# Moving the last but one batch's output stages into the last batch's slots

### Which function is being tuned?

```python
# x: 16 batches of 512 tokens x 256; 16 heads of 16
def reference(x, wq, bq, wk, bk, wv, bv, wo, bo, rhs):
    q, k, v = heads(layernorm(x) @ w + b for each of wq, wk, wv)
    q, k = rope(q, k)
    attn = softmax(q @ k.T * 16 ** -0.5)
    x = x + (attn @ v) @ wo + bo
    h = layernorm(x)
    s = max(absmax over a row of h, 1e-12) / 127
    r = max(absmax over a column of rhs, 1e-12) / 127
    return x + (round(h / s) @ round(rhs / r)) * s * r
```

### Which lines change?

Numbers in the table are offsets from the batch's first slot; 16 is the last batch's slot 0. For the last but one batch, the second half's reciprocal, its write to DRAM and its spreading move from slots 7, 8 and 9 of the last batch to 5, 5 and 6, y's scaling from slot 10 to 9, wo's four units from slots 12 and 13 to 10 and 11, LayerNorm's three steps from slots 12 to 14 to slots 10 to 12, and the quantisation, the transposes and the ffn products from the tail into slots 13, 14 and 15. The final addition of that batch moves up in VectorE's tail. In the same tail the last batch's second LayerNorm shift moves ahead of its first half's rounding.

```diff
-NEXT_TO_LAST = {SCALE_Y: 26, LOAD_RES: 12, ADD_BO: 15, LN2_REUSE: 27, LN2_FIRST: 28, LN2_SECOND: 29, LN2_APPLY: 30}
-NEXT_TO_LAST_WO = [(28, A), (28, E), (29, A), (29, E)]
+NEXT_TO_LAST = {RECIP[1]: 21, PUT[1]: 21, SPREAD[1]: 22, SCALE_Y: 25, LOAD_RES: 12, ADD_BO: 15, LN2_REUSE: 25,
+                LN2_FIRST: 26, LN2_SECOND: 27, LN2_APPLY: 28, QUANT_MAX: 29, QUANT_ROUND: 29}
+NEXT_TO_LAST_UNITS = {("wo", 0): (26, A), ("wo", 1): (26, C), ("wo", 2): (27, A), ("wo", 3): (27, C),
+                      ("xqT", 0): (30, E), ("ffn", 0): (31, A), ("ffn", 1): (31, E)}
...
# POOL's tail
-            rows = ffn_rows(LAST - 1)
-            pool.wait_ge(quant_step, 3 * LAST)
-            for n in range(TT):
-                last = nc.gpsimd.tensor_scalar(rows[:, n, :], rows[:, n, :], f_inv[:, n:n + 1], ROUND, ALU.mult, ALU.add)
-            last.then_inc(f_rounded, 1)
-            pool.wait_ge(f_rounded, LAST)
-            nc.gpsimd.tensor_scalar(xq[:, :, :], rows[:, :, :], 1.0, -ROUND, ALU.mult, ALU.add).then_inc(xq_done, 1)
...
# ACT's tail: its copy of the last but one batch's xqT is left out
...
# DVE's tail
             invert_last(2, 0, 0, TT)
-            quant_scale(LAST - 1)
+            dve.wait_ge(shared_free, filled("ffn", 1, LAST - 1))
+            nc.vector.tensor_tensor(ffn_rows(LAST - 1)[:, :, :], residual(LAST - 1)[:, :, :], ffn_rows(LAST - 1)[:, :, :],
+                                    ALU.add).then_inc(next_final, 1)
...
             add_last(1)
-            quantise_last(0)
+            max_last(0)
             shift_last(1)
-            move_next_ffn(0)
-            move_next_ffn(1)
-            quantise_last(1)
-            dve.wait_ge(next_ffn_moved, 2)
-            nc.vector.tensor_tensor(ffn_rows(LAST - 1)[:, :, :], residual(LAST - 1)[:, :, :], ffn_rows(LAST - 1)[:, :, :],
-                                    ALU.add).then_inc(next_final, 1)
+            round_last(0)
+            max_last(1)
+            round_last(1)
             finish_last(0)
             finish_last(1)
...
# PE's tail
-            pe.wait_ge(xq_done, LAST)
             pe.wait_ge(shared_free, len(ORDER))
-            (8 transposes into shared, then 8 products with rhs_q into scores[0])
```

More of the change, by code:

```diff
@@ L91, in unit_table @@
             slot = place(b, offset)
-            if b == LAST - 1 and name == "wo":
-                offset, pos = NEXT_TO_LAST_WO[n]
+            if b == LAST - 1 and (name, n) in NEXT_TO_LAST_UNITS:
+                offset, pos = NEXT_TO_LAST_UNITS[name, n]
                 slot = 16 * b + offset
@@ L314, in build @@
         last_final = sem("last_final")
[L315 to L318, removed]
         next_final = sem("next_final")
@@ L708, in _ @@
                 last.then_inc(last_applied, 1)
[L709 to L715, removed]
             for half, bank in enumerate((y_acc, shared)):
                 act.wait_ge(last_xq_turned, half + 1)
-                act.wait_ge(next_ffn, 2)
+                act.wait_ge(shared_full, filled("ffn", 1, LAST - 1))
                 nc.scalar.copy(xqT[:, :, half * 2 * P:(half + 1) * 2 * P],
@@ L990, in _ @@
             scale_last(3, 1, 2, TT)
[L992 to L998, removed]
             def add_last(half):
@@ L1021, in shift_last, with max_last @@
                                                in1=last_rstd[:, two], op0=ALU.mult, op1=ALU.mult).then_inc(last_ln, 1)
-            def quantise_last(half):
+            def max_last(half):
                 two = slice(2 * half, 2 * half + 2)
@@ L1030, in quantise_last, with round_last @@
                 nc.vector.reciprocal(last_inv[:, two], last_scale[:, two]).then_inc(last_quant, 1)
+            def round_last(half):
+                two = slice(2 * half, 2 * half + 2)
                 dve.wait_ge(last_quant, 3 * half + 3)
@@ L1036, in quantise_last @@
                 if half == 0:
-                    dve.wait_ge(next_xq_turned, 1)
+                    dve.wait_ge(shared_full, filled("xqT", 0, LAST - 1))
                 nc.vector.tensor_scalar(xq[:, two, :], f[:, two, :], ROUND, None, ALU.subtract).then_inc(last_xq, 1)
```

### What did one profiled run look like?

One profiled execution on the slowest core, in us unless ns is written; L12 is line 12 of the kernel. 1 busy time (PEld: TensorE's weight loads), 2 busy tenths in 40 slices (PEclk: granted clock), 3 DMA queues, 4 the chain that ended last, 5 costly groups with the idle time before them and its releaser, 6 DMA issues.

```text
span 1095.1 us, 16576 instructions
## 1 busy us (share of the span) xinstructions
PE 1044.6 (95%) x5694; PEld 451.7 (41%) x5694; DVE 856.3 (78%) x1204; ACT 753.1 (69%) x1442; POOL 605.9 (55%) x648
## 2 busy tenths in 40 slices
PE   7579999999999999999999999999999999998986
PEld 5233333444444444444444444444444444432333
DVE  6596767788788878878887878788887888788756
ACT  2157777777677777777777777777777777776661
POOL 2271444739285574829567582947658293853141
PEclk9689999999999999999999999999999999999998
DMA  4312042323324243332324322341433233243011
GB/s 140 112 60 77 12 137 60 109 68 107 100 69 124 75 117 62 107 96 82 117 68 131 83 84 86 97 120 51 136 79 98 72 107 88 57 130 89 21 50 39
DMA packets 95078, 96.24 MB, mean 88 GB/s; under 512 B 15251, under 2 KB 90899, under 8 KB 94995
## 3 DMA queue, kind: packets, MB, share of 16 engines
q1 hardware_dynamic: 91682, 92.31, 29.4%
q10 hardware_dynamic: 3312, 2.89, 0.9%
HBM read 27.00 MB, written 8.88 MB: 33 GB/s over the span
## 4 chain that ended last, share of the span: by engine, by line
PE 88%; DVE 5%; DMA 2%; POOL 2%; ACT 1%; issue 1%; SPq 1%; DVEq 0%; POOLq 0%; ACTq 0%
PE y_acc L1197 22%; PE scoresT L1164 20%; PE scores L1179 19%; PE shared L1148 11%; PE shared L1139 10%; PE shared L1109 2%; DVE rowmax L872 1%; PE shared L1105 1%; PE shared L1132 1%; DMA yT<-recips 1%; PE scores L1252 1%; DMA xn<-in_L_attn_x_dram 1%; PE scores L1085 0%; ACT parts L585 0%; POOL xn L470 0%
## 5 line engine op out<-in xcount | busy, mean ns | idle before, releaser
L872 DVE TENSOR_REDUCE rowmax<-scores 128x2 f32<-128x1024 f32 x512 | 616.0, 1218 | 151.4 <-PE scores L1179 149.1
L640 ACT ACTIVATE probs<-scoresT 128x512 f32<-128x512 f32 x1024 | 595.8, 603 | 150.9 <-PE scoresT L1164 135.4
L1164 PE MATMUL scoresT<-q_stack,k_stack 98*128 98x512 bf16 x1024 | 389.3, 383 | 10.2 <-ACT probs L640 5.3
L1179 PE MATMUL scores<-k_stack,q_stack 96*128 96x512 bf16 x1024 | 307.9, 382 | 7.3 <-DVE rowmax L872 7.3
L1197 PE MATMUL y_acc<-probs,v_ones 128*17 128x512 f32 x2016 | 266.1, 600 | 0.0
L1164 PEld LDWEIGHTS scoresT<-q_stack,k_stack 98*128 98x128 bf16 x1024 | 98.4, 97 | 212.7 <-ACT probs L640 141.7
L1179 PEld LDWEIGHTS scores<-k_stack,q_stack 96*128 96x128 bf16 x1024 | 98.8, 99 | 113.2 <-DVE rowmax L872 18.0
L523 POOL TENSOR_TENSOR f<-x,f 128x1024 f32<-128x1024 f32 x14 | 33.4, 2386 | 154.6 <-DVE f L855 154.6
L624 ACT ACTIVATE qk<-shared,bqk 128x256 f32<-128x256 f32 x120 | 57.2, 477 | 76.7 <-PE shared L1139 76.7
L509 POOL TENSOR_SCALAR f<-f,f_inv 128x256 f32<-128x256 f32 x56 | 25.9, 482 | 119.4 <-DVE f_inv L940 119.4
L533 POOL TENSOR_TENSOR parts<-qk,cos_sb 128x512 f32<-128x512 f32 x30 | 50.2, 1673 | 54.5 <-ACT qk L624 54.5
(11 more groups left out here) (161 smaller groups left out, 951.7 us busy)
## 6 DMA issues: line engine op xcount, KB each, us to landing
q_stack<-parts SPq DMA_DIRECT2D x192, 128.0 KB
k_stack<-parts SPq DMA_DIRECT2D x186, 128.0 KB
xn<-in_L_attn_x_dram SPq DMA_DIRECT2D x16, 512.0 KB, 4.1
y_raw<-y_quad SPq DMA_DIRECT2D x120, 64.0 KB
yT<-recips SPq DMA_DIRECT2D x30, 256.0 KB
x<-in_L_attn_x_dram SPq DMA_DIRECT2D x15, 512.0 KB, 4.3
out_dram<-f SPq DMA_DIRECT2D x14, 512.0 KB, 5.2
q_stack<-maxparts SPq DMA_DIRECT2D x128, 4.0 KB, 2.6
```

The lines of the kernel that those rows point to most:

```text
L640: nc.scalar.activation(probs[:, h % 8, kt, :], scoresT[kt % 2][:, :], ACT.Exp, scale=SCALE).then_inc(exp_done, 1)
L872: nc.vector.tensor_reduce(rowmax[:, g % 2, col:col + 2], scores[pair][:, :, :], AX.X, ALU.max).then_inc(rowmax_done, 1)
L1164: nc.tensor.matmul(scoresT[kt % 2][:, :], k_stack[:, b % 2, h, kt * P:(kt + 1) * P], q_stack[:, b % 2, h, :], start=True, stop=True).then_ ...
L1179: last = nc.tensor.matmul(scores[pair][:, u, :], q_stack[0:ROWS, b % 2, h, qt * P:(qt + 1) * P], k_stack[0:ROWS, b % 2, h, :], start=True, ...
```

### How fast was the old version?

| | us |
|---|---|
| median of 3 runs | 1096.16 (1093.98 to 1096.23) |
| the profiled execution's own time | 1096.93 |
| its span in the trace | 1095.1 |
| TensorE busy in the span | 1044.6 (95%) |
| VectorE busy | 856.3 (78%) |
| ScalarE busy | 753.1 (69%) |
| GpSimd busy | 605.9 (55%) |
| granted TensorE clock, mean | 0.98 |

### What happened to the run time?

Slower: a run takes 0.84% more time than it did.

| | before | changed |
|---|---|---|
| median, us | 1096.20 (1093.98 to 1096.32, 4 runs) | 1104.01 (1103.68 to 1105.51, 4 runs) |
| ratio of the runs | | 1.0084 (95%: 1.0071 to 1.0097) |
| profiled execution's own time, us | 1096.93 | 1104.18 |
| span in the trace, us | 1095.1 | 1102.4 |

The kernel before has one run more here than ahead of the prediction. The changed kernel is slower by 7.8 us in the medians and by 7.3 us in the profiled pair (1104.18 - 1096.93).

A forecast was written before the change was run, and what follows sets the result against it. TensorE and ScalarE were taken to alternate from the last batch's slot 9, VectorE to set the end from 1080.5 us. 4.3 + 0.9 + 0.5 - 1.4 = 4.3 us slower: 1100.6 us, 8 in 10 between 1097.8 and 1103.4 us.

The forecast's parts named there:

- wo's packing: Slots 10 and 11: wo's units, closer together on the shared bank, add some tenths, about given back by earlier y scaling.
- the term of the slow clock: Behind TensorE's stand in slot 14: the granted clock may fall, for up to 1 us more; 0.5 us in the sum.
- TensorE stands about 4.3 us for GpSimd's chain: Slot 14, before the transposes: rounded rows need 11.5 us, TensorE's own work 7.2 us, so it stands about 4.3 us.
- Batch 13's final addition stands in the chain: GpSimd's slot 12: the addition stands behind LayerNorm, takes 2.4 us and covers VectorE's maximum, ahead of the rounding.
- Transposes and ffn products add about 0.9 us before the tail: Slots before the tail: the moved transposes and first ffn half add about 0.9 us.
- The tail gains 1.4 us: Tail: moves (1.65 us) and final addition leave VectorE; last rounding about 1.3 us earlier, then TensorE and ScalarE bound; gain 1.4 us.

### Why was the prediction right in direction and too small?

The kernel got slower as forecast, but by 7.8 us in the medians and not by the 4.3 us of the forecast's sum: 1104.0 us lies 0.6 us above the range. The main cause of the slowdown is that TensorE comes to batch 14's transposes in slot 14 and must stand 4.42 us until GpSimd has rounded the rows, and that it works at a lower clock behind that. From the last score products of slot 14 to the tail's products with v the changed kernel took 12.46 us, against 5.01 us before. With those transposes fed from a constant, so that they wait for nothing, it took 5.90 us, 6.56 us less, and the whole kernel 1.0016 of the time before, in place of 1.0084.

The step that failed is wo's packing, which was put at nothing on balance and cost 1.69 us; beside it the term of the slow clock, 0.5 us in the sum, measured 2.0 us. Step by step:

- **TensorE stands about 4.3 us for GpSimd's chain.** Right in size, 4.42 us, but partly by luck: its two sides were each about 1 us too short, and the errors cancelled. From the end of slot 11's work (1057.42 us) TensorE took 8.2 us to the end of slot 14's scores (7.2 forecast). Its rows show waits for ScalarE's exponentials that the forecast left out: 0.47 us in slot 12, and in slots 13 and 14 pairs of score products that take 0.80 and 0.88 us in place of 0.60. The transposes could start 12.7 us after the same point (11.5 forecast, from terms that add up to 11.4). In that chain one small LayerNorm operation on GpSimd took 0.67 us in place of 0.20, and the rounding waited 0.34 us for VectorE's inverse, which the forecast had covered by the addition before it.
- **Batch 13's final addition stands in the chain.** Right: on GpSimd it ran from 1064.24 to 1066.61 us, between LayerNorm and the rounding.
- **Transposes and ffn products add about 0.9 us before the tail.** Right: with the wait gone, the way from slot 14's last score products to the tail took 5.90 us against 5.01 before.
- **The slow clock behind the stand costs 0.5 us, up to 1.** Mis-sized: it cost 2.0 us. With the stand filled with 19 score products, the wait's end unchanged, the granted clock stayed at 1.00 and the same way took 10.46 us in place of 12.46.
- **wo's packed units cost some tenths, which the earlier y scaling gives back.** This step failed. From slot 8 to the last score products of slot 14 the changed kernel took 24.06 us, 1.69 us more than before. With two PSUM banks of their own for wo's units, in the same slots, that fell to 22.30 us: the cost was the turn of the one shared bank, four times in two slots, with one score product of work between. The places in the diff could have told it: before, eight products with v, about 1 us, lay between the first and the second unit and between the second and the third.
- **The tail gains 1.4 us.** Right for the end: from VectorE's second addition to the last batch's x to its last operation the changed kernel took 10.41 us against 11.97, 1.56 us less. Counted from that addition the last rounding starts 1.43 us earlier (1.3 forecast), and behind it VectorE waits for TensorE, as forecast. With the transposes and ffn products of batch 14 put back in the tail this part took 11.91 us, and the gain was gone. Another 0.47 us ahead of it were not foreseen: in the kernel before, GpSimd's rounding (1.05 us from 1072.92 us) ran beside VectorE's spreading of the reciprocals, which took 0.90 us from 1073.34; the same operation took 0.42 or 0.43 us in all five kernels here whose rounding had left the tail, and in each of them the way from the tail's products with v to that second addition took 11.80 or 11.81 us against 12.28 before.

Sum of the measured terms: 4.56 (the stand: 10.46 us with it filled less 5.90 us without the wait) + 2.00 + 0.89 + 1.69 - 1.56 - 0.47 = 7.11 us, where 4.3 + 0.5 + 0.9 + 0 - 1.4 = 4.3 us were forecast.

The Trainium skill, "TensorE: Matmul & The Clock Gate", section "Part 1: The HAM clock gate", says that the clock has two levels, 1.2 and 2.4 GHz, and that the lower is the one without activity. The trace agrees: TensorE stood 4.42 us, and the clock was then granted at 0.50, the 1.2 GHz level, for 3.6 us in which it was busy all the time.

In the profiled pair the terms leave nothing over: slot 8 starts 0.13 us later in the changed kernel, and 7.11 + 0.13 are the 7.24 us by which VectorE's last operation ends later. What stays open is a remainder of the timed ratio: 1.0084 (1.0071 to 1.0097) is 7.8 to 10.6 us, a little more than these traces show.

### What carries over to other kernels?

Work that is moved from a tail into an engine's fixed order can stop all that stands behind it: before moving it, add up the producer's whole chain, with what else stands in that producer's order, and compare it with what the consumer has to do until it gets there. When a step waits several microseconds, price the slower clock behind the wait from rows at the lower level as a term of its own: here it was 2.0 us behind 4.42 us of standing. Units that share one buffer need work between them at least as long as one emptying of it; count what lies between them in program order, not the mean load of the slots. Here one score product of 0.38 us lay between them, and four turns cost 1.76 us.

### What did the runs show of the hardware that was not expected?

- A stand of 4.42 us cost another 2.0 us afterwards. Four products of wo took 2.02 us behind it and 1.08 us with the stand filled.
- Small operations of VectorE and GpSimd took several times as long beside certain operations of the other. DVE's and POOL's timelines of the changed kernel:

```profile
1060.96 0.69 DVE L948 TENSOR_TENSOR parts<-parts 128x512 f32<-128x512 f32 x1
...
1065.57 1.07 DVE L921 TENSOR_SCALAR f_scale<-f_amax 128x4 f32<-128x4 f32 x1
1066.67 0.18 DVE L923 RECIPROCAL f_inv<-f_scale 128x4 f32<-128x4 f32 x1
```

```profile
1061.04 0.67 POOL L459 TENSOR_TENSOR ln<-mv,ln 128x4 f32<-128x4 f32 x1
```

VectorE's scale (L921), on 4 numbers a partition, takes 0.17 us elsewhere in the same trace. Here it ends at 1066.64 us, right behind GpSimd's addition, which ends at 1066.61, and in the four other kernels with this order it took 1.11 or 1.12 us and ended 0.02 or 0.03 us behind that addition as well. GpSimd's row (L459) takes 0.20 us elsewhere; here it stood beside VectorE's spreading of the reciprocals (L948), an operation with two inputs in SBUF, which ran from 1060.96 to 1061.65 us, and ended 0.06 us behind it. The Trainium skill, "SBUF — State Buffer", section "Who interferes with whom", says that VectorE and GpSimd share one pair of ports as an exclusive lock, and that a VectorE operation with two SBUF inputs contends there with a GpSimd operation that reads SBUF, as a tensor_scalar in a mode that uses both of VectorE's pairs can too. The ends of these rows agree with that; no run here shows by itself that the ports are the cause. In GpSimd's chain the two rows made 0.47 us in LayerNorm and the 0.34 us of idle time before the rounding.
